# A lookup stage re-ordered on all engines: index chunks of 64 partitions, gate and up slices first, late weights last

## The chip, the cores and the metric

One Trainium2 chip, eight cores, one launch. Two cores share a batch element: each gets all 1024 tokens of it and gives back half of them. The cores don't talk to each other. The metric is the device time of the slowest core in microseconds (us).

## The reference

Two transformer layers on x of shape (4, 1024, 256), float32. What matters here is layer 0:

```python
xn = _layernorm(x, axis=-1)
x = x + attn0(xn) + ffn0(xn)
# attn0: h = layernorm(xn)*g+b; query, keys, values = lin(h, Wq/Wk/Wv)
#   qw = exp(lin(query, Wqa, bqa)*scale); qw = qw/cumsum(qw, axis=1); pooled_query = cumsum(qw*query, axis=1)
#   mixed = pooled_query*keys; the same again with Wka; then pooled_keys*values
# ffn0: w = lut[idx] for gate, up and down (lut has 16 entries, idx is int32)
#   h = silu(x @ gate.T) * (x @ up.T); out = h @ down.T
```

Layer 1 is a 16-head softmax attention beside a mixture of eight experts; the change does not touch its code.

## The kernel before, in words

Layer 0 cannot multiply before its feed-forward weights exist: 16-entry lookups have to turn some 4300 columns of indices on 128 partitions into float weights. This is the **lookup stage**. The columns are cut into nine slices (`LOOKUPS`, lines 156 to 161): six slices of gate and up weights (five of 464 columns, one of 432) and three of down weights (512 columns each), in the order gate-up 0, gate-up 1, down, gate-up 2, gate-up 3, down, and so on. A slice takes four steps ("quads"). In each, VectorE (DVE) compares the indices, spread in four copies over the partitions, with four table entries (`masks`, line 721; a 128 x 4n bf16 mask), and TensorE (PE) makes 12 small matmuls of the mask with the table in three bf16 parts (`look_up`, line 423). Then ScalarE (ACT) copies the slice out of PSUM rounded to the high part (`keep`, line 587) and VectorE subtracts it for the low part (`keep_low`, line 729). Slice i uses PSUM bank i modulo 4, and a slice waits for the `keep_low` of the slice four before it.

The indices reach this form by a round trip, in five **chunks** (`CHUNKS`, line 171: slice 0 alone, then pairs). SyncE (SP) issues all DMAs on one queue. `load_raw` (line 309) brings the int32 indices into SBUF, two DMAs for a slice, one for each half of the 128 partitions; ACT converts a chunk to bf16 (`convert`, line 582); `store_rows` (line 318) writes it to HBM, rows of 32 partitions; `load_indices` (line 322) reads it back, each HBM row four times, one DMA for a chunk. `store_rows` waits for the conversion, `load_indices` for the store, and all that is queued behind them on SP waits as well.

Between the lookup steps the program has other work, in an order written out by hand for each engine: the layer norm (`normalise`, line 605), eight transposes of the normalised tokens (`turn`, line 438, placed by `TURNS`) with their splits into high and low part (`turned_high`, `turned_low`), the split of the five attention weights (`weight_high`, `weight_low`, `bias_of`, and on PE `bias_of_norm`), four query projections (`QUERIES`), their split (`split_high`, `split_low`) and four second projections (`SECONDS`) with their exponentials. After slice 8 PE goes on with `gate_and_up`, whose first call uses two of the four lookup banks and waits for `keep_low` of slice 7. VectorE goes on with `sum_up` (a scan), `reciprocal` and `product`. A slice's place in this order is its number `(i, step)`:

```python
TURNS = {(0, 3): [(0, 0), (0, 1), (0, 2), (0, 3)], (2, 1): [(1, 0)], (2, 2): [(1, 1)], (2, 3): [(1, 2), (1, 3)]}
QUERIES = {(2, 3): [0, 1, 2, 3]}
SECONDS = {(3, 1): [0], (3, 3): [1], (4, 3): [2, 3]}
```

GpSimd (POOL) builds constants in the first 14 us and then waits for the first scan (`times`, line 384). Once all 36 masks are made, SP loads layer 1's weights (`load_ahead`, line 110): the query, key and value weights and the router first, then gate and up, which take the place of the indices.

Of the kernel before, what the change touches and what calls it, by code (L numbers as in the profile page):

```python
# [79 lines left out]
def build(nc, a, out):  # L80
    with ExitStack() as whole:
# [40 lines left out]
        idx_rows = [nc.dram_tensor(f"idx_rows{c}", [QUARTER, 4 * n], BF16) for c, n in enumerate(CHUNK_COLS)]  # L122
        with ExitStack() as layer0:
            run_layer0(nc, a, idx_rows, raw["qkv"], layer0, sem, x_sb, order, ident, mean, var, rstd, shift, (stats, pair), eps_col, routing,
                       region, load_ahead)
# [31 lines left out]
LOOKUPS = []  # L157
for _c in range(C0):
    LOOKUPS.append((4 * sum(F0C[:_c]), 4 * F0C[_c]))
    if _c % 2:  # L160
        LOOKUPS.append((GU0 + (_c - 1) * D, 2 * D))
# [9 lines left out]
CHUNKS = [(0,), (1, 2), (3, 4), (5, 6), (7, 8)]  # L171
# [23 lines left out]
def run_layer0(nc, a, idx_rows, spare_sb, scope, sem, x_sb, order, ident, mean, var, rstd, shift, stat_raw, eps_col, routing, region,  # L195
               load_ahead):
# [6 lines left out]
    def indices(c):  # L203
# [70 lines left out]
    def raw_arrived(c):  # L274

        return raw_idx_in[c % 2], 2 * 16 * sum(len(CHUNKS[k]) for k in range(c % 2, c + 1, 2))
# [4 lines left out]
    def indices_arrived(c):  # L281
        return idx_in[c % 2], 16 * (c // 2 + 1)
# [15 lines left out]
    TURNS = {(0, 3): [(0, 0), (0, 1), (0, 2), (0, 3)], (2, 1): [(1, 0)], (2, 2): [(1, 1)], (2, 3): [(1, 2), (1, 3)]}  # L298
    QUERIES = {(2, 3): [0, 1, 2, 3]}
# [1681 lines left out]
```

## Time and profile before

| what | us |
|---|---|
| median of 3 runs | 388.81 (388.53 to 389.16) |
| the profiled execution | 381.68 |
| its span on the slowest core (core 5) | 379.7 |
| spans of the eight cores | 376.2 to 379.7 |
| PE, VectorE, ACT, POOL busy | 317.0, 252.9, 188.1, 126.5 |

The span is from the first to the last instruction of one core; 1.98 us of the profiled execution lie around it. Busy time of PE is modelled from pipelined matmuls. Times of single instructions below are from core 5, counted from the span's start.

### The profile page before, as it was taken

To read this page: it belongs to the slowest core of one execution; us is meant where nothing else is said; L and a number is where in the kernel's file an instruction comes from. 1 tells how busy PE (TensorE), PEld (TensorE's weight loads), DVE (VectorE), ACT (ScalarE), POOL (GpSimd) and SP (SyncE) were. 2 spreads that over 40 slices of the span, in tenths; PEclk is the share of its full clock that TensorE was granted. 3 is DMA by queue.
4 is the path that set the end of the run, shared out by engine and by line. 5 is a ranking of instruction groups with operands and counts; after the bars stand their busy time and mean duration, and the time that the engine had idled before them with its cause. 6 is when DMAs were issued, how large, how long until landed. Compare 5 with 4: busy or idle time off the path is not lost.

```text
span 379.7 us, 5454 instructions; the slowest of 8 cores (376.2 to 379.7 us)
## 1 busy us (share of the span) xinstructions
PE 317.0 (83%) x1979; PEld 199.3 (52%) x1979; DVE 252.9 (67%) x400; ACT 188.1 (50%) x335; POOL 126.5 (33%) x128
## 2 busy tenths in 40 slices
PE   0078969796998997958994989989899999998975
PEld 0043735464776786856973867777523323322224
DVE  3567735889979599373579576777698888850004
ACT  2295742331344511437574424424477777787671
POOL 8400000038626453406975658646301001010000
PEclk9998988899699898996989899999999999999999
DMA  4976281059000000007059992000000000000001
GB/s 87 254 195 185 52 237 58 2 148 293 24 0 0 2 1 3 0 9 210 0 180 195 176 183 45 0 2 0 1 2 1 3 0 4 0 1 3 0 0 57
DMA packets 21608, 24.79 MB, mean 65 GB/s; under 512 B 3774, under 2 KB 18766, under 8 KB 21582
## 3 DMA queue, kind: packets, MB, share of 16 engines
q1 hardware_dynamic: 21582, 24.44, 26.5%
q8 instruction: 16, 0.26, 0.3%
q14 instruction: 10, 0.08, 0.1%
HBM read 20.41 MB, written 3.98 MB: 64 GB/s over the span
## 4 chain that ended last, share of the span: by engine, by line
PE 37%; DVE 7%; ACT 4%; POOL 4%; issue 2%; DMA 1%; ACTq 0%; DVEq 0%; POOLq 0%
PE ps L1432 8%; PE ps L1414 7%; PE ps L1422 5%; PE ps L1344 2%; PE ps L53 2%; PE ps L54 2%; PE ps L55 2%; POOL k_stack L1272 2%; PE ps L1389 2%; PE ps L1393 2%; PE ps L1391 2%; ACT parts L1608 2%; ACT parts L1624 1%; DVE half_max L1727 1%; DVE equal L1764 1%
## 5 line engine op out<-in xcount | busy, mean ns | idle before, releaser
L1608 ACT ACTIVATE parts<-ps 128x512 f32<-128x512 f32 x128 | 65.8, 600 | 23.2 <-PE ps L1414 23.2
L1817 DVE TENSOR_REDUCE half_max<-ps 128x1 f32<-128x512 f32 x90 | 56.0, 682 | 8.2 <-PE ps L1422 8.0
L433 PE MATMUL ps<-mask,table 128*32 128x464 bf16 (+2 forms) x432 | 30.7, 441 | 26.4 <-DVE mask L726 26.3
L1414 PE MATMUL ps<-q_stack,k_stack 99*128 99x512 bf16 x128 | 45.3, 382 | 4.6 <-ACT parts L1608 3.2
L388 POOL TENSOR_TENSOR stage<-stage 128x512 f32<-128x512 f32 x8 | 14.7, 1856 | 72.1 <-DVE stage L776 72.1
L433 PEld LDWEIGHTS ps<-mask,table 128*32 128x32 bf16 x432 | 11.9, 111 | 42.3 <-issue 24.8
L1432 PE MATMUL ps<-parts,v_sb 128*32 128x512 f32 x256 | 34.1, 605 | 0.1
L1727 DVE TENSOR_REDUCE half_max<-ps 128x1 f32<-128x512 f32 x38 | 26.1, 687 | 12.1 <-PE ps L1344 12.1
L1422 PE MATMUL ps<-k_stack,q_stack 96*128 96x512 bf16 x90 | 33.7, 380 | 0.4 <-DVE half_max L1817 0.4
L1414 PEld LDWEIGHTS ps<-q_stack,k_stack 99*128 99x128 bf16 x128 | 11.7, 97 | 39.2 <-ACT parts L1608 24.7
L53 PE MATMUL ps<-xt_hi,gu_hi 128*128 128x512 f32 (+2 forms) x56 | 27.8, 496 | 2.7 <-DVE qkv L1748 2.7
L787 DVE RECIPROCAL stage<-stage 128x512 f32<-128x512 f32 x8 | 26.7, 3342 | 0.0
L726 DVE TENSOR_SCALAR mask<-region,entry 128x1856 bf16<-128x1856 bf16 (+2 forms) x36 | 23.7, 710 | 4.3 <-PE ps L433 2.5
L53 PE MATMUL ps<-xt_hi,f_hi 128*116 128x512 f32 (+1 forms) x48 | 20.3, 424 | 4.5 <-DVE hid L768 4.5
L381 POOL TENSOR_TENSOR hid_lo<-hid,hid_hi 116x512 fp32r<-116x512 f32 (+1 forms) x12 | 16.3, 1361 | 21.4 <-ACT hid_hi L652 21.4
L54 PE MATMUL ps<-xt_hi,gu_lo 128*128 128x512 f32 (+2 forms) x56 | 22.1, 395 | 0.0
L1254 POOL TENSOR_TENSOR m_parts<-neg_max,zeros 128x16 bf16<-128x16 f32 x4 | 0.9, 220 | 63.6 <-DVE neg_max L1813 63.6
L55 PE MATMUL ps<-xt_lo,gu_hi 128*128 128x512 f32 (+2 forms) x56 | 22.0, 393 | 0.0
L1235 POOL TENSOR_TENSOR hid_parts<-qkv,hid_parts 128x512 fp32r<-128x512 f32 (+1 forms) x13 | 17.2, 1321 | 13.3 <-ACT hid_parts L1601 13.3
L1824 DVE RECIPROCAL inv<-ps 128x16 f32<-128x16 f32 x4 | 1.0, 258 | 30.9 <-PE ps L1441 30.9
L54 PE MATMUL ps<-xt_hi,f_lo 128*116 128x512 f32 (+1 forms) x48 | 20.0, 417 | 0.0
L55 PE MATMUL ps<-xt_lo,f_hi 128*116 128x512 f32 (+1 forms) x48 | 19.8, 414 | 0.0
(239 smaller groups left out, 775.3 us busy)
## 6 DMA issues: line engine op xcount, KB each, us to landing
k_stack<-k_parts SPq DMA_DIRECT2D x24, 128.0 KB, 5.0
region<-idx_rows SPq DMA_DIRECT2D x2, 976.0 KB, 8.4
k_parts<-parts SPq DMA_DIRECT2D x4, 384.0 KB, 2.6
q_stack<-q_parts SPq DMA_DIRECT2D x24, 64.0 KB, 5.0
region<-in_gate_w SPq DMA_DIRECT2D x2, 704.0 KB, 8.9
region<-in_up_w SPq DMA_DIRECT2D x2, 704.0 KB, 7.1
dn<-in_down_w SPq DMA_DIRECT2D x1, 1408.0 KB, 9.4
x_sb<-in_x SPq DMA_DIRECT2D x2, 512.0 KB, 6.2
```

Of the source, the lines that this page charges most:

```text
L53: pe.matmul(out, w_hi, x_hi, start=first, stop=False, skip_group_check=True)
L54: pe.matmul(out, w_lo, x_hi, start=False, stop=False, skip_group_check=True)
L55: return pe.matmul(out, w_hi, x_lo, start=False, stop=last, skip_group_check=True)
L433: ins = pe.matmul(ps[j * QUARTER:(j + 1) * QUARTER, i % LOOK_BANKS, 0:cols], table[:, r, quad, :], mask[:, n % MASKS, j, 0:cols], start=(q ...
L726: dve.tensor_scalar(mask[:, m % MASKS, :, 0:n], indices(c)[:, :, lo:lo + n], entry[:, quad:quad + 1], None, ALU.is_equal).then_inc(mask_ok, 1)
L787: dve.reciprocal(sums[:, u, :], sums[:, u, :]).then_inc(recip_ok, 1)
L1414: pe.matmul(ps[:, n % 3, :], k_stack[hg][0:ROWS + PART, j, s * P:(s + 1) * P], q_stack[hg][0:ROWS + PART, j, :], start=True, stop=True).th ...
L1422: pe.matmul(ps[:, max_bank(g, u), :], q_stack[g][0:ROWS, j, qt * P:(qt + 1) * P], k_stack[g][0:ROWS, j, kh * BLK:(kh + 1) * BLK], start=Tr ...
L1432: ins = pe.matmul(o_ps[32 * j:32 * j + VW, :], v_sb[:, s, h, :], probs[:, s % 2, j, :], start=(s == 0), stop=(s == KT - 1))
L1608: act.activation(probs[:, s % 2, j, :], ps[:, (HG * t + j) % 3, :], ACT.Exp, scale=1.0 / HD ** 0.5).then_inc(exp_ok, 1)
L1727: dve.tensor_reduce(half_max[:, u // HU, u % HU:u % HU + 1], misc, AX.X, ALU.max, negate=True).then_inc(first_reduced, 1)
L1817: dve.tensor_reduce(half_max[:, g % 2, u:u + 1], ps[:, max_bank(g, u), :], AX.X, ALU.max, negate=True).then_inc(reduced, 1)
```

## The change

Chunks: six in place of five, with the slices in flat order (six of gate and up, then three of down), so that a chunk is one run of columns. Raw indices of a chunk come with one DMA onto 64 partitions, both halves side by side, and stay so through the conversion and the store; `load_indices` is two DMAs for a chunk. The small tables are loaded behind the first two chunks. Conversions move ahead of `keep`, projections and splits; the weights Wk, Wka and Wv are loaded behind all indices into the place of the layer-1 query, key and value weights, whose load moves behind those of gate and up; their preparation on PE, ACT and VectorE moves behind slice 8.

```diff
-LOOKUPS = []                      # gate-up, gate-up, down, ...
+LOOKUPS = [(4 * sum(F0C[:c]), 4 * F0C[c]) for c in range(C0)] + [(GU0 + c * D, 2 * D) for c in range(0, C0, 2)]
-CHUNKS = [(0,), (1, 2), (3, 4), (5, 6), (7, 8)]
+CHUNKS = [(0,), (1, 2), (3, 4), (5, 6), (7,), (8,)]
-idx_rows [QUARTER, 4 * n]
+idx_rows [HALF_P, 2 * n]
@@ sync
-            for i in CHUNKS[c]:
...
-                for h in range(2):
-                    sp.dma_start(raw_idx[c][halves[h], at:at + n], a["idx"][0:HALF_P, h, lo:lo + n])
+            sp.dma_start(raw_idx[c].rearrange("p (h f) -> p h f", h=2), a["idx"][0:HALF_P, :, lo:lo + CHUNK_COLS[c]])
-            sp.dma_start(idx_rows[c].ap().rearrange("r (j f) -> j r f", j=4), row_idx[c])
+            sp.dma_start(idx_rows[c].ap(), row_idx[c])
+            for q in range(2):
+                rows = idx_rows[c].ap()[q * QUARTER:(q + 1) * QUARTER, :]
+                copies = rows.rearrange("r (e f) -> r e f", e=1).broadcast_to([QUARTER, 4, n])
...
         load_indices(0)
         store_rows(1)
         load_raw(2)
+        load_indices(1)
+        load_raw(3)
+        store_rows(2)
         load ln_g, ln_b, Wq, Wqa with their biases
-        load_indices(1)
-        store_rows(2)
-        load_raw(3)
+        load_indices(2)
         load_raw(4)
-        load_indices(2)
         store_rows(3)
+        load_raw(5)
         store_rows(4)
+        load_indices(3)
+        store_rows(5)
+        load_indices(4)
+        load_indices(5)
         load_weights(("k", "ka", "v"), w_in)
-        load_indices(3)
-        load_indices(4)
@@ tensor
-TURNS = {(0, 3): [(0, 0), (0, 1), (0, 2), (0, 3)], (2, 1): [(1, 0)], (2, 2): [(1, 1)], (2, 3): [(1, 2), (1, 3)]}
-QUERIES = {(2, 3): [0, 1, 2, 3]}
-SECONDS = {(3, 1): [0], (3, 3): [1], (4, 3): [2, 3]}
+TURNS = {(0, 3): [(0, 0), (0, 1), (0, 2), (0, 3)], (1, 1): [(1, 0)], (1, 3): [(1, 1)], (2, 1): [(1, 2)],
+         (2, 3): [(1, 3)]}
+QUERIES = {(3, 1): [0, 1], (3, 3): [2, 3]}
+SECONDS = {(4, 1): [0, 1], (5, 1): [2], (5, 3): [3]}
 bias_of_norm(WQ): from between the first transposes to behind (2, 3), and waits for all eight turned_low
 bias_of_norm(WK), bias_of_norm(WV): from (6, 1) to behind slice 8
@@ scalar, the order after normalise(0)
+ keep 0, convert 2, 4 turned_high, normalise(1), convert 3, keep 1, 2 turned_high, keep 2, 2 turned_high,
+ weight_high WQ and WQA, convert 4, convert 5, queries and split_high, keep 3, queries, exponentials with
+ split_high, keep 4, keep 5, exponentials, keep 6, 7, 8, weight_high WK, WKA, WV, silu
@@ vector, the order after the masks of slice 0
+ keep_low 0, 4 turned_low, masks 1, masks 2 (2 steps), 2 turned_low, keep_low 1, masks 2, 2 turned_low,
+ keep_low 2, masks 3 (2), bias and weight_low WQ and WQA, masks 3, masks 4 (2), 2 split_low, keep_low 3,
+ masks 4, masks 5 (1), 2 split_low, keep_low 4, masks 5, masks 6 (2), keep_low 5, masks 6, sum_up twice,
+ masks 7 (2), keep_low 6, masks 7, masks 8 (2), keep_low 7, masks 8, keep_low 8, bias and weight_low
+ WK, WKA, WV, reciprocal, product, ...
```

## Rows read from the trace of the kernel before

**Rows 1.** The page: the span, and the busy time of the engines.

```profile
span 379.7 us, 5454 instructions; the slowest of 8 cores (376.2 to 379.7 us)
...
PE 317.0 (83%) x1979; PEld 199.3 (52%) x1979; DVE 252.9 (67%) x400; ACT 188.1 (50%) x335; POOL 126.5 (33%) x128
```

**Rows 2.** Windows; columns: stretch, length, busy of five engines, PE clock, DMA share, GB/s.

```profile
17.44:82.50 65.06, 54.49 (x554) 30.97 (x555) 43.68 (x82) 34.23 (x60) 1.26 (x1) 0.90 0.46 123
...
55.20:60.40 5.20, 5.14 (x30) 2.94 (x31) 3.99 (x7) 0.56 (x1) 0.00 (x0) 0.50 0.59 197
71.10:74.30 3.20, 3.20 (x36) 1.38 (x40) 3.20 (x6) 0.00 (x0) 0.00 (x0) 0.50 0.02 5
```

**Rows 3.** Timeline of VectorE; start, duration, engine, line, tiles; idle before in brackets.

```profile
24.27 0.64 DVE L732 TENSOR_TENSOR f_lo<-ps,f_hi 128x464 fp32r<-128x464 f32 x1 [3.31 <-ACT f_hi L591]
...
28.99 3.87 DVE L726 TENSOR_SCALAR mask<-region,entry 128x1856 bf16<-128x1856 bf16 x6
...
52.76 1.29 DVE L762 TENSOR_TENSOR c_lo<-stage,c_hi 128x512 fp32r<-128x512 f32 x2 [5.00 <-ACT c_hi L633]
...
57.01 1.42 DVE L726 TENSOR_SCALAR mask<-region,entry 128x2048 bf16<-128x2048 bf16 x2 [1.19 <-DMA region<-idx_rows]
...
82.50 3.35 DVE L787 RECIPROCAL stage<-stage 128x512 f32<-128x512 f32 x1
```

**Rows 4.** Timeline of PE: three starts, of which two follow a wait.

```profile
62.04 3.95 PE L433 MATMUL ps<-mask,table 128*32 128x512 bf16 x72
...
71.09 5.25 PE L433 MATMUL ps<-mask,table 128*32 128x432 bf16 x72 [1.93 <-DVE mask L726]
...
95.76 0.75 PE L53 MATMUL ps<-xt_hi,f_hi 128*116 128x512 f32 x1 [4.51 <-DVE hid L768]
```

**Rows 5.** Timeline of PE: two matmuls of a projection, one behind the other.

```profile
39.23 0.39 PE L54 MATMUL ps<-xt_hi,w_lo 128*128 128x512 f32 x1
...
39.47 0.39 PE L55 MATMUL ps<-xt_lo,w_hi 128*128 128x512 f32 x1
```

**Rows 6.** Groups by shape, VectorE, 17 to 82.5 us: count, busy us, mean ns.

```profile
L726 DVE TENSOR_SCALAR mask<-region,entry 128x1856 bf16<-128x1856 bf16 x20 | 13.0, 697 | 3.1 <-PE ps L433 2.5 <-DMA region<-idx_rows 0.5
L726 DVE TENSOR_SCALAR mask<-region,entry 128x2048 bf16<-128x2048 bf16 x12 | 8.5, 747 | 1.2 <-DMA region<-idx_rows 1.2
L756 DVE TENSOR_TENSOR xt_lo<-ps,xt_hi 128x512 fp32r<-128x512 f32 x8 | 5.3, 686 | 2.0 <-ACT xt_hi L617 2.0
...
L776 DVE TENSOR_TENSOR_SCAN stage<-one,stage 128x512 f32<-128x512 f32 x2 | 2.4, 1214 | 0.0
```

**Rows 7.** Groups by shape, ACT, 0 to 80 us: the shortest and the longest conversion.

```profile
L585 ACT ACTIVATE qkv<-stage 128x976 bf16<-128x976 int32 x1 | 1.0, 1016 | 2.4 <-DMA stage<-in_idx 2.4
...
L585 ACT ACTIVATE qkv<-stage 128x464 bf16<-128x464 int32 x1 | 0.6, 589 | 4.2 <-DMA stage<-in_idx 4.2
```

**Rows 8.** Timeline of SP's DMA issues: start, time to issue, tiles.

```profile
6.91 0.67 SPq L320 DMA_DIRECT2D idx_rows<-qkv  x1
...
11.02 0.61 SPq L328 DMA_DIRECT2D region<-idx_rows  x1
...
12.30 2.77 SPq L315 DMA_DIRECT2D stage<-in_idx  x4
...
19.44 0.57 SPq L328 DMA_DIRECT2D region<-idx_rows  x1
...
48.67 3.09 SPq L328 DMA_DIRECT2D region<-idx_rows  x2
```

**Rows 9.** The page's DMA issues: count, size, us from issue to landing.

```profile
region<-idx_rows SPq DMA_DIRECT2D x2, 976.0 KB, 8.4
```

**Rows 10.** Windows: a stretch in which a 244 KB store of rows runs alone.

```profile
42.90:43.90 1.00, 1.00 (x5) 0.78 (x5) 0.52 (x1) 1.00 (x2) 0.00 (x0) 1.00 0.26 100
```

**Rows 11.** Timeline of VectorE: a scan beside a POOL product, and one alone.

```profile
92.82 2.21 DVE L798 TENSOR_TENSOR_SCAN stage<-one,stage 128x512 f32<-128x512 f32 x1
...
98.80 1.15 DVE L798 TENSOR_TENSOR_SCAN stage<-one,stage 128x512 f32<-128x512 f32 x1
```

More of the change, by code:

```diff
@@ L274, in raw_arrived @@
     def raw_arrived(c):
-        return raw_idx_in[c % 2], 2 * 16 * sum(len(CHUNKS[k]) for k in range(c % 2, c + 1, 2))
+        return raw_idx_in[c % 2], 16 * (c // 2 + 1)
     def rows_stored(c):
@@ L662, in _ @@
         normalise(0)
+        keep(0)
         convert(2)
-        keep(0)
-        for t in range(2 * KD - 1):
+        for t in range(2 * KD):
             turned_high(0, t)
+        normalise(1)
+        convert(3)
+        keep(1)
+        for t in range(KD):
+            turned_high(1, t)
+        keep(2)
+        for t in range(KD, 2 * KD):
+            turned_high(1, t)
         weight_high(WQ)
@@ L669, in _ @@
         weight_high(WQA)
-        turned_high(0, 2 * KD - 1)
-        normalise(1)
-        keep(1)
-        turned_high(1, 0)
-        turned_high(1, 1)
-        convert(3)
-        keep(2)
-        turned_high(1, 2)
-        turned_high(1, 3)
+        convert(4)
+        convert(5)
         act.wait_ge(bias_ok, 2)
@@ L698, in _ @@
         weight_high(WV)
-        keep(6)
-        keep(7)
-        keep(8)
         silu_of(0)
@@ L856, in _ @@
         keep_low(0)
-        for t in range(2 * KD - 1):
+        for t in range(2 * KD):
             turned_low(0, t)
+        dve.wait_ge(*indices_arrived(1))
+        masks(1, range(QUADS))
+        masks(2, (0, 1))
+        for t in range(KD):
+            turned_low(1, t)
+        keep_low(1)
+        masks(2, (2, 3))
+        for t in range(KD, 2 * KD):
+            turned_low(1, t)
+        keep_low(2)
+        dve.wait_ge(*indices_arrived(2))
+        masks(3, (0, 1))
         dve.wait_ge(w_first_in, 6 * 16)
@@ L863, in _ @@
         weight_low(WQA)
[L864 to L872 removed]
+        masks(3, (2, 3))
+        masks(4, (0, 1))
         for c in range(KD):
             split_low(0, 0, c)
[L875 to L879 removed]
         keep_low(3)
@@ L882, in _ @@
         dve.wait_ge(*indices_arrived(3))
-        masks(5, (0, 1))
+        masks(5, (0,))
+        for c in range(KD):
+            split_low(0, 1, c)
         keep_low(4)
-        masks(5, (2, 3))
+        masks(5, (1, 2, 3))
         masks(6, (0, 1))
@@ L888, in _ @@
         masks(6, (2, 3))
+        for c in range(KD):
+            sum_up(0, 0, c)
+        dve.wait_ge(*indices_arrived(4))
+        masks(7, (0, 1))
+        keep_low(6)
+        masks(7, (2, 3))
+        dve.wait_ge(*indices_arrived(5))
+        masks(8, (0, 1))
+        keep_low(7)
+        masks(8, (2, 3))
+        keep_low(8)
         dve.wait_ge(w_in, 6 * 16)
```

135 lines of the change are left out of this document (60 added, 75 removed).

## The prediction

> **What bounds the kernel now.** I read the page first: PE is the busiest engine, at 83% of the span [rows 1], but that is a mean over stages. The windows give the lookup stage by itself: from the first mask at 17.44 us to the first reciprocal at 82.50 us [rows 3] VectorE is busy 43.7 of 65.1 us and PE 54.5 [rows 2]. Neither is full: they take turns waiting. The timeline of VectorE shows where: 3.31 us for the first `keep`, 5.00 us for the split of the second queries, 1.19 us for indices [rows 3]. The timeline of PE shows the other side: 1.93 us for a mask ahead of 71.09 us [rows 4], and PE's clock is at its lower level, 1.2 GHz, behind such waits: granted 0.50 from 55.2 to 60.4 us and from 71.1 to 74.3 us [rows 2].
>
> What the stage hands on is VectorE's position. From 82.50 us on VectorE runs without a gap through its reciprocals of 3.35 us [rows 3], and PE, which arrives early, waits 4.51 us for it until 95.76 us [rows 4]. So the end moves by what VectorE gains at the first reciprocal; a gain of PE alone is lost in that wait. Behind it nothing is tied to a fixed time, so I let the whole shift reach the end.
>
> **The change part by part.** The work of VectorE in the stage stays the same: 36 masks, nine `keep_low`, eight `turned_low`, four `split_low`, the weights, two scans. Wk, Wka and Wv move from the middle to behind slice 8, and the two scans from there to ahead of slice 7's masks: at 1.21 us each [rows 6] they take about what the weights give back. What can change is idle time, 65.1 - 43.7 = 21.4 us [rows 2]. I walk the new order through all engines at the durations of the rows.
>
> *Start of the stage.* Chunk 0's raw indices are first on SP instead of third, with one DMA in place of two. An issue takes 0.6 to 0.7 us (four took 2.77) [rows 8], so they land about 1 us earlier. The conversion is wider: 928 columns on 64 partitions. From 589 ns at 464 columns and 1016 at 976 [rows 7] a column costs 0.83 ns: 0.98 us, 0.4 more. x is issued 0.6 us earlier, and the statistics with it. The first mask starts near 16.9 us, 0.5 earlier. The small tables come later, but in front of the statistics VectorE has spare time.
>
> *Conversions.* All six: 0.98 + 1.76 + 1.76 + 1.78 + 1.06 + 1.06 = 8.4 us of ACT against about 4.6 now, by the same slope [rows 7]. `convert(2)`, 1.8 us, stands behind `keep(0)` and ahead of the first `turned_high`, where VectorE waits for it. `keep(0)` itself comes earlier, since a conversion leaves its front, but the first `turned_low` falls near 25.1 us. Without the weights of the query between them, the masks of slice 1 start near 27.8 us instead of 28.99 [rows 3]: 1.2 us earlier.
>
> *Do indices come in time?* Rows of 32 partitions in four pieces were stored with a DMA share of 0.26 at 100 GB/s [rows 10], a quarter of the engines. The new store has 64 whole rows. The Trainium skill (DMA: Bandwidth & Descriptors, "Why a DMA increments its semaphore by 16 and not by 1") says the count of engines is the largest up to 16 that divides the slowest dimension of both sides: four with the old pattern, 16 with the new one; by that rule the trace agrees, and a store would shrink by some 2 us. My sum doesn't need it. Chunk 1 was requested at 19.44 us [rows 8]; it now goes ahead of Wq and Wqa and, at 8.4 us to landing [rows 9], arrives by 27.8 us with the old store too. That leaves it on the edge; any gain of the new store gives it slack. `load_indices` issues twice, 7 more issues of 0.6 us in all, but `load_raw` issues 12 fewer: SP gains 3 us, hidden either way.
>
> *Slices 1 to 3.* `normalise(1)` and `convert(3)` hold ACT to 32.7 us, so VectorE waits 2.3 us for the turned tokens near 32, and PE stands about 2 us near 38 us for the last ones, as the query's bias now waits for all eight `turned_low`. VectorE starts the masks of slice 3 near 41.0 us, PE the first query projection near 43.3 us, where it now has begun before 39.23 [rows 5]. PE is then the bound: a projection is six matmuls 0.24 us apart [rows 5], 1.4 us; a lookup step 3.95/6 = 0.66 us [rows 4]. With four first and two second projections and six steps between them PE runs full to 55.8 us, and the wait of 5.00 us on VectorE shrinks to 3.1 us near 52.
>
> *Chunk 3.* Its load stands on SP behind `store_rows(4)`, which waits for `convert(4)`, which stands on ACT behind the query's weights: 44.5 us, plus 8.4 us [rows 9] = 52.9 us at worst (now 48.67 [rows 8] and 57.01 [rows 3]). The one mask that needs it lies in front of a split that can't start before 54.7 us, so 1.2 us of slack are left.
>
> *Slices 5 to 8.* VectorE takes up the masks of slice 5 at 57.3 us, and from there it is nearly full: 15 masks of 0.62 to 0.70 us (the durations of 0.70 and 0.75 overlap by 50 ns [rows 6]) are 10.3 us, four `keep_low` of 0.64 to 0.69 [rows 3, 6] 2.7, two scans with their carries 2.6, waits for PE and ACT 2.2: `keep_low(8)` ends at 75.1 us. Wk, Wka and Wv then wait for PE's biases and take 2.6 us: the reciprocal starts at 78.4 us. Wk, Wka, Wv themselves land near 59 us and are hidden by 15 us of lookups. The layer-1 weights start 4 us earlier, the query part last, hidden by the rest of layer 0.
>
> The walk has PE at 2.4 GHz except over slice 1. It has three more waits near 2 us, of the size behind which the rows show the lower clock [rows 2, 4]. One of them in the chain, ahead of the second projection of unit 2 near 58 us, costs half of a stretch like the 3.2 us [rows 2], 1.6 us. Price of the scans' move: POOL's two products start under the masks of slice 7. A scan that started beside a POOL product took 2.21 us against 1.15 alone [rows 11], so each can hold a mask by up to 1.06 us; the bounds are 0 and 2.1, and nothing in the trace has a mask there. I take 0, as the mask writes bf16 and the scan float32 and only one row speaks for the delay. The sum: 82.5 - (78.4 + 1.6) = 2.5 us earlier.
>
> The sum is made against the profiled 381.68 us, of which 379.7 are the span: 379.2 us. The median of the runs is 7.1 us above the profiled execution; I take the same difference off: 388.81 - 2.5 = 386.3 us.
>
> **The rivals.**
>
> *Chunk 3 comes late (slower).* The place is SP's queue: `load_indices(3)` behind `store_rows(4)` behind `convert(4)`, behind the weights of the query, behind the last `turned_low`. If slices 1 and 2 run at the lower clock, eight steps of 0.66 us take twice that, 5.3 us more, of which some 4 us are not covered. Then chunk 3 lands at 56.9 us, where it does today, but VectorE still has two of its four splits and the masks of four slices to do, and PE two projections behind them. From the slack of 1.2 us on each microsecond counts: 2.8 us, and with the 1.6 us of clock the reciprocal starts at 78.4 + 2.8 + 1.6 + 1.2 (PE's two projections at the lower clock) = 84.0 us: 1.5 us slower, 390.3 us. For it: a mean clock of 0.90 over 65.1 us is 13 us at the lower level, of which the two stretches hold only 8.4 [rows 2]; the rest lies elsewhere in the stage. Against: I have slice 1 at that clock in the walk already.
>
> *The masks are held by POOL (no change).* A mask may lose more than the scan did, as it moves 1856 elements a partition in 0.65 us [rows 6] where the scan moves 512 in 1.15 [rows 11], and so may use more of what POOL uses. With 2.1 us lost on the full stretch of VectorE the gain is 0.4 us: 388.4 us. The Trainium skill (SBUF — State Buffer, "Who interferes with whom") says that VectorE in its two-port modes and GpSimd exclude each other for a whole instruction; the rows agree as to the scan, and no row shows it for a mask.
>
> *PE stays at 2.4 GHz (more).* Then the 1.6 us stay: 4.1 us, 384.7 us. For it: waits of 2 us are as short as the one that the rows show ahead of a low clock, 1.93 us [rows 4].
>
> *The 64 partitions are slow to fill.* Each old raw load already went to 64 partitions and the two halves followed one another, so there is little to lose; a conversion that misses its data by 1 us costs at most that 1 us, inside the range. The Trainium skill (SBUF — State Buffer, "Door 1: The DMA port swizzle") says that 64 partitions reach only half of the ports and half the rate; by the 27 GB/s of a port that it states, an estimate is that loads of 464 to 944 KB take 1 to 2 us longer than on 128 partitions; that is no difference to the 64 of before.
>
> **How the numbers follow.** A measurement of this kernel can tell about 0.2%, 0.8 us, from no change. My forecast of 2.5 us has 0.54 (own range 1 to 4 us gained, 384.8 to 387.8), PE at full clock 0.16, masks held by POOL 0.12, chunk 3 late 0.18. Faster is 0.54 + 0.16 = 0.70, same 0.12, slower 0.18. The range takes the full-clock case with 2 us more for index arrivals and PE waits that I set too late, and the late chunk without its worst part: 382.7 to 390.0 us.
>
> **What would show it.** In the changed profile: first mask near 16.9 us, masks of slice 1 near 27.8, first query projection near 43.3, `keep_low(8)` ending between 75 and 77, the first reciprocal near 80 instead of 82.5; conversions of 1.75 us; a store with a DMA share well over 0.26. Wrong if the masks of slice 5 wait for indices beyond 54.7 us, if a mask beside POOL takes over 1 us, or if PE's wait of 4.51 us is not the place that takes up the difference.

## The result, and the profile after

The kernel after the change takes 390.03 us (median of 20 runs, 387.44 to 393.3), the kernel before 387.14 us (20 runs, 380.79 to 399.9) in the same measurement: 2.9 us or 0.75% by the medians. The ratio is 1.0185, 95% interval 1.0152 to 1.0217. The forecast was 386.3 us and faster. It came out slower, and the median lies just above the upper end of the range, 390.0 us.

The profiled execution takes 388.21 us, of which 386.3 us are the span of its slowest core, core 1. A ratio is taken over the fast runs alone, and of the kernel before these are mostly runs without any core at a lower clock (20 runs from 380.79 us up), of which the kernel after has almost none (from 387.44 us up), so a ratio mixes the length of the stage with the share of such cores. Cores fall into two groups: full-clock cores (mean granted clock 0.93 or more), and cores that are granted 0.81 from some 85 us on and take about 8 us longer. As the slowest core counts, one such core gives the longer time. So two numbers are followed here: the start of the first reciprocal, where the lookup stage hands over, as the median over eight cores; and the span of full-clock cores against those of the kernel before on the same chip.

The page of the kernel after, span and busy times, against [rows 1]:

```profile
span 386.3 us, 5453 instructions; the slowest of 8 cores (378.8 to 386.3 us)
PE 326.5 (85%) x1979; PEld 209.0 (54%) x1979; DVE 255.0 (66%) x400; ACT 192.3 (50%) x336; POOL 126.2 (33%) x128
```

VectorE is busy 2.1 us more than before, PE 9.5 us. Windows of the kernel after on core 1: the lookup stage, two stretches behind PE's wait at the query's bias, and one behind a later wait; columns as in [rows 2]:

```profile
17.78:83.35 65.57, 51.04 (x548) 28.27 (x549) 45.28 (x82) 35.99 (x60) 3.88 (x2) 0.95 0.45 117
42.00:44.00 2.00, 1.96 (x25) 1.10 (x28) 1.69 (x5) 1.50 (x4) 0.00 (x0) 0.67 0.00 0
44.00:46.00 2.00, 2.00 (x15) 1.05 (x8) 2.00 (x5) 1.93 (x2) 0.00 (x0) 0.50 0.00 1
60.00:64.00 4.00, 3.23 (x42) 1.82 (x42) 3.19 (x6) 0.00 (x0) 0.00 (x0) 1.00 0.01 4
```

On the slowest cores the stage is about as long as before (65.6 against 65.1 us [rows 2]) although PE's mean clock in it rose from 0.90 to 0.95: the gain of the clock was spent elsewhere. By the medians over eight cores it grew, from 63.1 us (18.05 to 81.14) to 65.7 (17.44 to 83.17). VectorE's timeline on core 1 shows where, against [rows 3]:

```profile
17.78 0.70 DVE L742 TENSOR_SCALAR mask<-region,entry 128x1856 bf16<-128x1856 bf16 x1 [0.82 <-DMA region<-idx_rows]
...
28.27 3.14 DVE L742 TENSOR_SCALAR mask<-region,entry 128x1856 bf16<-128x1856 bf16 x5
...
34.99 1.29 DVE L772 TENSOR_TENSOR xt_lo<-ps,xt_hi 128x512 fp32r<-128x512 f32 x2 [2.71 <-ACT xt_hi L634]
...
41.76 1.31 DVE L742 TENSOR_SCALAR mask<-region,entry 128x1856 bf16<-128x1856 bf16 x2
...
53.57 0.67 DVE L742 TENSOR_SCALAR mask<-region,entry 128x1728 bf16<-128x1728 bf16 x1 [1.23 <-PE ps L452]
57.80 0.69 DVE L778 TENSOR_TENSOR c_lo<-stage,c_hi 128x512 fp32r<-128x512 f32 x1 [3.56 <-ACT c_hi L650]
...
60.05 3.14 DVE L742 TENSOR_SCALAR mask<-region,entry 128x1728 bf16<-128x1728 bf16 x5
64.91 0.61 DVE L748 TENSOR_TENSOR f_lo<-ps,f_hi 128x432 fp32r<-128x432 f32 x1 [1.72 <-ACT f_hi L608]
65.44 1.41 DVE L742 TENSOR_SCALAR mask<-region,entry 128x2048 bf16<-128x2048 bf16 x2
66.76 1.22 DVE L794 TENSOR_TENSOR_SCAN stage<-one,stage 128x512 f32<-128x512 f32 x1
...
68.08 1.21 DVE L794 TENSOR_TENSOR_SCAN stage<-one,stage 128x512 f32<-128x512 f32 x1
...
69.41 3.17 DVE L742 TENSOR_SCALAR mask<-region,entry 128x2048 bf16<-128x2048 bf16 x2
...
79.65 0.69 DVE L748 TENSOR_TENSOR f_lo<-ps,f_hi 128x512 fp32r<-128x512 f32 x1 [1.57 <-ACT f_hi L608]
80.95 0.16 DVE L767 TENSOR_TENSOR bias<-ps,b_raw 128x2 f32<-128x2 f32 x1 [0.61 <-PE ps L479]
...
83.35 3.35 DVE L805 RECIPROCAL stage<-stage 128x512 f32<-128x512 f32 x1
```

Compare the group at 65.44 with the one at 69.41: the same instruction, shape and count (x2), 1.41 us and 3.17 us. What lies beside the second is in POOL's timeline of the same core, the two products that the first scan releases:

```profile
68.16 3.88 POOL L406 TENSOR_TENSOR stage<-stage 128x512 f32<-128x512 f32 x2 [54.37 <-DVE stage L794]
```

The second scan, which began 0.08 us before the first product, kept its 1.21 us; the masks, which began while a product ran, did not keep theirs.

PE's timeline on core 1 has the other loss. Behind a wait, 24 lookup matmuls take 2.37 us that take 1.36 a little later, and the first matmuls of the projection start 0.60, 0.43 and 0.36 us apart, which are 0.23 to 0.24 us apart at full clock [rows 5]. At the end stands the wait of [rows 4]:

```profile
41.44 1.02 PE L479 MATMUL ps<-ln_b,stage 128*128 128x1 f32 x8 [1.98 <-DVE xt_lo L772]
42.51 2.37 PE L452 MATMUL ps<-mask,table 128*32 128x464 bf16 x24
44.80 0.80 PE L53 MATMUL ps<-xt_hi,w_hi 128*128 128x512 f32 x1
45.40 0.63 PE L54 MATMUL ps<-xt_hi,w_lo 128*128 128x512 f32 x1
45.83 0.53 PE L55 MATMUL ps<-xt_lo,w_hi 128*128 128x512 f32 x1
46.19 0.39 PE L53 MATMUL ps<-xt_hi,w_hi 128*128 128x512 f32 x1
...
48.38 1.36 PE L452 MATMUL ps<-mask,table 128*32 128x464 bf16 x24
...
60.77 0.73 PE L452 MATMUL ps<-mask,table 128*32 128x432 bf16 x12 [1.89 <-DVE mask L742]
...
96.64 0.51 PE L53 MATMUL ps<-xt_hi,f_hi 128*116 128x512 f32 x1 [2.10 <-DVE hid L784]
```

Together the slow stretch costs 1.0 us on the lookups and 0.7 on the projection, 1.7 us. Behind the wait of 1.89 us ahead of 60.77 the granted clock stayed at 1.00.

The handover works as the prediction says: the reciprocal starts 0.85 us later than in [rows 3] and the product of PE behind it 0.88 us later than in [rows 4]. Up to there the slowest cores of the two profiles differ by less than 1 us; the rest of their difference of 6.6 us in span arises behind it. Windows of the kernel after for 85 to 245 us, first core 1, then core 4:

```profile
core 1: us, PE busy (x) PEld busy (x) DVE busy (x) ACT busy (x) POOL busy (x), PEclk, DMA share, GB/s
85.00:245.00 160.00, 146.01 (x695) 122.08 (x694) 112.94 (x155) 63.39 (x106) 87.39 (x68) 0.78 0.40 81
...
core 4: us, PE busy (x) PEld busy (x) DVE busy (x) ACT busy (x) POOL busy (x), PEclk, DMA share, GB/s
85.00:245.00 160.00, 138.87 (x729) 113.76 (x728) 118.08 (x163) 66.01 (x112) 91.62 (x72) 0.94 0.33 77
```

Core 1 works at a mean granted 0.78 in this stretch (a steady 0.81 with short falls to 0.50), core 4 at 0.94. In the same time core 4 starts 34 matmuls more. The spans follow: 385.0 to 386.3 us on cores 0, 1, 6 and 7, 378.8 to 379.8 on the other four. In the profiled execution of the kernel before no core is of the slower kind.

### The profile page after: what moved, and what is told of

Its sections match the earlier page's. It is cut to its first block, busy times and chain, and to the rows that moved or that the text cites. A ratio compares the mean times of both kernels' runs of the same rounds, so it can differ in the third digit from the quotient of the medians.

```text
span 386.3 us, 5453 instructions; the slowest of 8 cores (378.8 to 386.3 us)
## 1 busy us (share of the span) xinstructions
PE 326.5 (85%) x1979; PEld 209.0 (54%) x1979; DVE 255.0 (66%) x400; ACT 192.3 (50%) x336; POOL 126.2 (33%) x128
## 4 chain that ended last, share of the span: by engine, by line
PE 43%; DVE 7%; ACT 3%; issue 1%; DMA 1%; ACTq 0%
PE ps L1451 8%; PE ps L1433 7%; PE ps L1441 5%; PE ps L53 4%; PE ps L54 3%; PE ps L55 3%; PE ps L1363 2%; PE ps L1408 2%; PE ps L1412 2%; PE ps L1410 2%; ACT parts L1627 2%; DMA q_stack<-m_rows 1%; DVE half_max L1746 1%; PE ps L1316 1%; PE ps L1460 1%
## 5 line engine op out<-in xcount | busy, mean ns | idle before, releaser
L452 PE MATMUL ps<-mask,table 128*32 128x464 bf16 (+2 forms) x432 | 28.6, 410 | 30.3 <-DVE mask L742 30.3
L452 PEld LDWEIGHTS ps<-mask,table 128*32 128x32 bf16 x432 | 10.6, 104 | 45.5 <-issue 22.6
L53 PE MATMUL ps<-xt_hi,gu_hi 128*128 128x512 f32 (+2 forms) x56 | 29.6, 529 | 0.0
L742 DVE TENSOR_SCALAR mask<-region,entry 128x1856 bf16<-128x1856 bf16 (+2 forms) x36 | 25.5, 757 | 2.2 <-PE ps L452 1.4
L54 PE MATMUL ps<-xt_hi,gu_lo 128*128 128x512 f32 (+2 forms) x56 | 23.5, 419 | 0.0
L55 PE MATMUL ps<-xt_lo,gu_hi 128*128 128x512 f32 (+2 forms) x56 | 23.4, 417 | 0.0
L53 PE MATMUL ps<-xt_hi,f_hi 128*116 128x512 f32 (+1 forms) x48 | 21.3, 444 | 2.1 <-DVE hid L784 2.1
L55 PE MATMUL ps<-xt_lo,f_hi 128*116 128x512 f32 (+1 forms) x48 | 21.1, 439 | 0.0
L54 PE MATMUL ps<-xt_hi,f_lo 128*116 128x512 f32 (+1 forms) x48 | 20.9, 436 | 0.0
```

The lines of the kernel that those rows point to most:

```text
L53: pe.matmul(out, w_hi, x_hi, start=first, stop=False, skip_group_check=True)
L54: pe.matmul(out, w_lo, x_hi, start=False, stop=False, skip_group_check=True)
L55: return pe.matmul(out, w_hi, x_lo, start=False, stop=last, skip_group_check=True)
L452: ins = pe.matmul(ps[rows, i % LOOK_BANKS, 0:cols], table[:, r, quad, :], mask[:, n % MASKS, 2 * q + h, 0:cols], start=(quad == 0 and r == 0),
L742: dve.tensor_scalar(mask[:, m % MASKS, :, 0:n], indices(c)[:, :, lo:lo + n], entry[:, quad:quad + 1], None, ALU.is_equal).then_inc(mask_ok, 1)
```

## Experiments

The kernels of e1 to e4, of e5 to e8, of e9 to e11 and of e12 to e15 were each timed side by side on one chip with the kernel before. The record numbers these chips 1, 14, 9 and again 1. "Stage" is the median over eight cores of the first reciprocal's start (81.14 us before, 83.17 us after), from one profiled execution each. For the kernel after it came out as 83.17, 83.66 and 84.01 in three executions, so a step of less than 1 us in it is not shown by it alone. "Full clock" is the median span of full-clock cores minus that of the kernel before on the same chip, with the 95% interval from resampling whole runs. "At 0.81" is the share of cores in all runs with a mean clock under 0.93, with that of the kernel before beside it in brackets; up to 0.08 of a row's cores are lower still (mean under 0.88), and are counted with them. The letters of theories in the expectations hold within e1 to e4, e5 to e11 and e12 to e15; each is named by its mechanism.

| run | chip | median, us | ratio, interval | stage | full clock | at 0.81 |
|---|---|---|---|---|---|---|
| e1 | 1 | 390.4 | 1.0061 (1.0030 to 1.0091) | 83.66 | +1.80 (1.10 to 2.60) | 0.65 (0.57) |
| e2 | 1 | 389.42 | 1.0056 (1.0020 to 1.0092) | 81.53 | +0.15 (-0.65 to 1.15) | 0.62 (0.57) |
| e3 | 1 | 383.67 | 0.9843 (0.9790 to 0.9896) | 82.16 | +1.00 (-0.35 to 1.70) | 0.12 (0.57) |
| e4 | 1 | 386.24 | 0.9860 (0.9832 to 0.9889) | 82.26 | +1.50 (0.30 to 2.70) | 0.16 (0.57) |
| e5 | 14 | 389.27 | 1.0151 (1.0069 to 1.0233) | 80.92 | -0.75 (-1.55 to -0.05) | 0.65 (0.49) |
| e6 | 14 | 389.33 | 1.0020 (0.9843 to 1.0198) | 82.50 | +1.70 (0.95 to 2.40) | 0.54 (0.49) |
| e7 | 14 | 384.97 | 0.9901 (0.9863 to 0.9939) | 83.91 | +3.65 (3.00 to 4.25) | 0.05 (0.49) |
| e8 | 14 | 390.74 | 1.0033 (1.0004 to 1.0062) | 83.97 | +2.55 (1.75 to 3.25) | 0.60 (0.49) |
| e9 | 9 | 385.67 | 1.0020 (0.9989 to 1.0051) | 81.75 | +0.25 (-0.45 to 0.50) | 0.21 (0.06) |
| e10 | 9 | 382.92 | 1.0004 (0.9981 to 1.0026) | 82.06 | +0.70 (0.20 to 1.00) | 0.04 (0.06) |
| e11 | 9 | 381.91 | 0.9984 (0.9965 to 1.0002) | 82.45 | +0.15 (-0.40 to 0.70) | 0.06 (0.06) |
| e12 | 1 | 390.85 | 1.0117 (1.0024 to 1.0210) | 84.01 | +2.15 (1.35 to 3.40) | 0.46 (0.47) |
| e13 | 1 | 390.52 | 1.0121 (1.0024 to 1.0218) | 84.66 | +2.70 (1.65 to 3.60) | 0.61 (0.47) |
| e14 | 1 | 389.23 | 1.0079 (1.0021 to 1.0137) | 80.20 | -1.70 (-2.35 to -0.50) | 0.46 (0.47) |
| e15 | 1 | 388.23 | none given | 81.19 | -1.30 (-1.90 to -0.15) | 0.36 (0.47) |

**e1, the kernel after again** (no edit).

> The changed kernel itself, timed beside the one before on one chip, to have the clock and the span of every core for both. Theory A (the lookup stage itself is longer): cores with a mean clock of 0.945 or more take 379.5 us, some 2 to 3 us over the same cores of before, and the first reciprocal starts near 83.3 us where the kernel before has a median of 81.1. Theory B (the stage is no longer, and only the clock granted behind it costs): such cores are within 0.5 us of before, and the first reciprocal starts by 81.5 us.

The stage and the full-clock cores repeat the loss of 2 us, and the ratio is 1.006 here, not 1.0185. What the first measurement has beyond 0.6% is not the stage; it points to the mix of cores in the runs that are compared.

**e2, POOL waits for all masks.** One wait ahead of its first product:

```diff
+        wait(pool, mask_ok, NL * QUADS)
         times(0, 0)
```

> The changed kernel, with the first product of POOL held back until all 36 masks are made. Theory A1 (POOL holds the masks): the two masks of slice 7 behind the scans take 1.41 us instead of 3.17, the first reciprocal starts 1.0 to 1.8 us earlier than 83.3, and the time falls by 1 to 2 us against the changed kernel. Rival (the masks are late because TensorE frees their buffers late): the pair of masks stays near 3.2 us, and the time is the same within 0.5 us.

Timelines of VectorE and POOL on core 4 of this kernel:

```profile
69.12 1.41 DVE L743 TENSOR_SCALAR mask<-region,entry 128x2048 bf16<-128x2048 bf16 x2
...
77.61 0.69 DVE L749 TENSOR_TENSOR f_lo<-ps,f_hi 128x512 fp32r<-128x512 f32 x1 [1.57 <-ACT f_hi L609]
...
81.31 3.35 DVE L806 RECIPROCAL stage<-stage 128x512 f32<-128x512 f32 x1
```

```profile
76.18 2.50 POOL L406 TENSOR_TENSOR stage<-stage 128x512 f32<-128x512 f32 x2 [62.39 <-DVE mask L743]
```

The masks that took 3.17 us take 1.41 us once the products are elsewhere, and the stage is 2.1 us shorter than e1's. POOL gains too: 2.50 us for its two products in place of 3.88. Delaying them costs nothing here: they end at 78.68 us, and the reciprocal starts at 81.31. The theory that POOL holds the masks is shown.

**e3, only the scans moved.** The kernel before, with its two scans ahead of the masks of slice 7:

```diff
+        dve.wait_ge(constants, 2)
+        dve.wait_ge(w_lo_ok, 5)
+        for c in range(KD):
+            sum_up(0, 0, c)
         dve.wait_ge(*indices_arrived(4))
         masks(7, (0, 1))
...
-        dve.wait_ge(constants, 2)
         keep_low(8)
-        for c in range(KD):
-            sum_up(0, 0, c)
```

> The kernel before, with only the two first scans moved ahead of the masks of slice 7, behind the weights. Theory A1: a pair of masks takes about 3.2 us beside POOL's two products instead of 1.4, and as the scans themselves only change places, the kernel is slower than before by 1 to 2 us. Rival: masks take their 0.65 to 0.70 us and the time is that of before within 0.5 us, or faster by up to 1 us because the scans fill the waits of VectorE.

VectorE on core 4:

```profile
71.00 3.00 DVE L726 TENSOR_SCALAR mask<-region,entry 128x1728 bf16<-128x1728 bf16 x2
73.93 0.63 DVE L732 TENSOR_TENSOR f_lo<-ps,f_hi 128x464 fp32r<-128x464 f32 x1
74.48 2.56 DVE L726 TENSOR_SCALAR mask<-region,entry 128x1728 bf16<-128x1728 bf16 x4
```

Two masks beside POOL take 3.00 us, four without it 2.56. The mechanism is the same in the other kernel: the stage ends 1.0 us later. That its median is the lowest of e1 to e4, against the expectation, goes with the share of cores at the lower clock, 0.12 against 0.57.

**e4, the late weights inside.** The bias matmuls back to behind (6, 3), `weight_high` ahead of `keep(7)`, VectorE's part ahead of `keep_low(7)`:

```diff
+                if (i, step) == (6, 3):
+                    bias_of_norm(WK)
+                    bias_of_norm(WV)
```

> The changed kernel, with the preparation of Wk, Wka and Wv (biases on TensorE, rounding on ScalarE, rest on VectorE) taken back inside the lookups, between the masks of slice 8. Theory A2 (behind slice 8 the preparation is a chain over three engines that nothing fills: keep_low(8) ends at 80.3 us, the reciprocal starts at 83.35): the reciprocal starts 1 to 2.5 us earlier, and the time falls by as much. Rival (it only takes the place of other waits): within 0.5 us of the changed kernel.

The stage is 1.4 us shorter than e1's: between `keep_low(8)` and the reciprocal now lies nothing, but `keep_low(8)` itself starts later, since VectorE's 2.4 us moved ahead of it. By this order only the wait for PE and part of the work are saved; no run separates the two. On full-clock cores the difference to e1, 0.3 us, is within the intervals.

**e5, e2 and e4 together.**

> The changed kernel with both: POOL's first product held until all masks are made, and Wk, Wka and Wv prepared inside the lookups. Theory A (the two losses stand one behind the other on VectorE): alone they moved the median of the first reciprocal by 1.9 us (83.7 to 81.5) and by 1.2 us (83.5 to 82.3), so together it starts near 80.3 us, 0.8 us ahead of the kernel before, and cores with a mean clock over 0.93 take 377 us. Rival (one hides the other): 81.3 us or later.

With 80.92 us the stage is level with the kernel before, and full-clock cores are 0.75 us ahead of it. The share of cores at 0.81 did not fall, and the median stays where it was.

**e6, the query's bias early.** PE takes the bias at (2, 1) behind four `turned_low` instead of eight, VectorE the masks of slice 3 ahead of the last ones:

```diff
-                pe.wait_ge(x_lo_ok, 4 * KD)
+                pe.wait_ge(x_lo_ok, 2 * KD)
-                if (i, step) == (2, 3):
+                if (i, step) == (2, 1):
                     bias_of_norm(WQ)
```

> The changed kernel, with the query's bias on TensorE at step (2, 1), where it waits for four turned_low in place of eight, and two masks of slice 3 ahead of the last turned_low. Theory C (TensorE's wait of 1.98 us near 41.4 us and the low granted clock from 42.5 to 46 us behind it are what put the masks of slice 5 at 60 us): the wait is gone or shorter than 1 us, the first query projection starts 1.5 to 2.5 us earlier, and the first reciprocal 1.5 to 3 us earlier, at 80.5 to 82.0 us. Rival (VectorE and not TensorE sets that part): the reciprocal stays within 0.5 us of 83.4 us.

PE on core 4:

```profile
41.50 0.47 PE L53 MATMUL ps<-xt_hi,w_hi 128*128 128x512 f32 x1 [2.03 <-DVE bias L765]
...
43.18 0.63 PE L53 MATMUL ps<-xt_hi,w_hi 128*128 128x512 f32 x1
43.61 0.63 PE L54 MATMUL ps<-xt_hi,w_lo 128*128 128x512 f32 x1
```

In the median over cores the first projection starts at 42.5 us instead of 44.1, but a wait of 2.03 us stands ahead of it here, now for the bias itself, and the lower clock follows again (0.43 us from one matmul to the next). The stage gains some 0.7 to 1.5 us against the three executions of the kernel after. So the wait was moved, not removed.

**e7, PE waits ahead of gate and up.**

```diff
         bias_of_norm(WV)
+        pe.wait_ge(w_lo_ok, 5)
         gate_and_up(0)
```

> The changed kernel, with TensorE waiting at the end of the lookups until VectorE has Wk, Wka and Wv split: 2.4 us of idle TensorE added ahead of the gate and up matmuls, nothing taken away. Theory D (on many cores a granted clock of 0.81 holds from about 85 us to 245 us, in kernels that enter the gate and up matmuls at full clock behind 30 us at full clock; e3 and e4, which enter them at 0.50, had it on 12 and 16% of their cores, against 57 to 65% of the others): the clock at the entrance is 0.50, under 30% of the cores have the 0.81, and the median falls by 3 to 6 us below e1's 390.4 although work is only delayed. Rival (the share of such cores drifts with the chip and not with the kernel): the share stays at 45% or more, and the median is 0 to 2 us above 390.4.

Windows of core 4 around the entrance of `gate_and_up`:

```profile
80.00:84.00 4.00, 1.36 (x10) 1.23 (x10) 3.39 (x10) 3.51 (x6) 0.00 (x0) 0.96 0.96 248
84.00:88.00 4.00, 4.00 (x13) 2.90 (x11) 2.76 (x1) 0.60 (x1) 1.09 (x1) 0.62 0.96 255
```

PE idles 2.6 of 4 us and then starts at 0.62. Full-clock cores lose 3.65 us to the kernel before, and yet the median is some 5 us below those of the kernel after in the other measurements, as only 0.05 of the cores are at 0.81. This made an idle PE ahead of gate and up my theory of the share.

**e8, the store in four pieces as before.**

```diff
-            sp.dma_start(idx_rows[c].ap(), row_idx[c])
+            sp.dma_start(idx_rows[c].ap().rearrange("(j r) f -> j r f", j=4), row_idx[c])
```

> The changed kernel, with the rows of indices stored through the old pattern, four pieces of 16 partitions with the pieces as slowest dimension. By the prediction's reading a store then has a DMA share near 0.25 and a landing about 2 us later, and the indices of chunk 1 are requested later than 17.9 us by 1 to 2 us; nothing waits for that: the masks of slice 1 start at the same time within 0.5 us and the time is the same within 1 us. Rival (indices are on the path): the masks of slice 1 start later by 1 to 2 us and the time rises by 1 us or more.

Stage (83.97) and full-clock cores (+2.55) are as for the kernel after in its three measurements. Chunk 1 is requested at 17.88 us on core 1 of the kernel after and at 18.89 here, but on core 5 at 18.66 and 18.39: no difference beyond that of cores. The pattern of the store is hidden by the loads beside it. How fast the new pattern is alone, no run here shows, since no large store of the kernel after runs without loads beside it.

**e9, e10, e11: does the theory of e7 carry over?** e9 is the kernel before with PE waiting for the first scan ahead of `gate_and_up`. e10 and e11 have the edits of e2, e4 and e6 together and one wait: e10 for the last `keep_low`, e11 for POOL's second product. The diff shows the three in this order.

```diff
+        pe.wait_ge(sums_ok, 1)
         gate_and_up(0)
...
+        pe.wait_ge(kept_lo, NL)
         gate_and_up(0)
...
+        pe.wait_ge(times_ok, 2)
         gate_and_up(0)
```

> The kernel before, with one wait added and nothing else: TensorE holds the gate and up matmuls until the first scan is done, which leaves it idle for some 2.6 us. Theory D (an idle TensorE ahead of the gate and up matmuls keeps most cores from the granted clock of 0.81 behind them): the share of such cores falls from about 50% to under 20%, and the median falls by 3 to 6 us below that of the kernel before, to 383 to 386 us, while cores without it stay at 377 to 378.5. Rival (what e7 showed belongs to the changed kernel's order, or to a drift of the chip): the share stays over 35% and the median is the same or up to 2 us above.

> The changed kernel with e5 and e6 together, and TensorE waiting ahead of the gate and up matmuls for keep_low(8), some 1.4 us idle. Theory A with C: the first reciprocal starts near 80 us (median), and cores without the 0.81 take 375.5 to 377 us. Theory D: 1.4 us of idle TensorE is less than in e7; if the granted clock falls to 0.50 at the entrance, under 25% of the cores have the 0.81 and the median is near 382; if it stays at 1.00 there, the share is 50% or more and the median near 388.

> As e10, but TensorE waits for POOL's second product, some 2.7 us idle. Theory D: the clock at the entrance is 0.50, under 20% of the cores have the 0.81, cores without it take 376.5 to 378.5 us, and the median is 381 to 383 us, below both kernels and below e7's 384.97. Rival (the share does not follow the idle time): 40% or more of the cores have it, and the median stays at 387 to 390.

On this chip the kernel before has only 0.06 of its cores at 0.81, and 382.74 us. e9 has 0.21, more, not less, and its profile shows PE idle for 2.63 us ahead of gate and up on all eight cores, as in e7 (2.64 us). An idle PE alone does not lower the share. But on seven of e9's cores the granted clock stayed at 1.00 behind the wait, where in e7 it was 0.50 to 0.61 over the next 4 us on all eight. e10 and e11 are as good as the kernel before, no better, and their low shares prove nothing where that of the kernel before is low too.

PE on core 1 of e9:

```profile
78.97 0.49 PE L53 MATMUL ps<-xt_hi,f_hi 128*116 128x512 f32 x1 [2.63 <-DVE stage L777]
```

**e12 to e15, kernel or chip?** e12 is the kernel after; e13 the same with e10's wait; e14 the three edits without a wait; e15 is e11 again.

> The kernel after itself, again, beside the kernels of this call on one chip. Both theories: cores at full clock take 379.3 us (2 us over the kernel before's 377.4). Theory C (which cores show the granted clock of 0.81 from 85 us on depends on what PE does on its way into gate and up): over half of its cores show it, whatever the chip, and the ratio is 1.01 to 1.02. Rival (it depends on the chip alone): its share of such cores is that of the kernel before on this chip, and the ratio is 1.005.

> The kernel after, with PE's gate and up waiting for the last keep_low, some 1.4 us in place of the 2.4 us of the wait for the late weights; nothing else changed. Theory C: the wait, not what it waits for, changes the share of cores at 0.81, so this one also falls to under 0.2 beside over 0.5 of the kernel after, and the median falls by 3 to 5 us, although cores at full clock lose up to 1 us (380 us). Rival: the share is as that of the kernel after on this chip, and the time 0 to 1 us longer.

> The kernel after with three edits (POOL's first product waits for all masks, preparation of the late weights back inside the lookups, the query's bias early) and no wait of PE. By the sum of the single edits the first reciprocal starts at 80.5 to 82.0 us and cores at full clock take 377 to 378 us. Theory C: without the wait some half of the cores show 0.81, and the median is 385 us or more; rival: its share is that of the kernels beside it.

> The same three edits with PE waiting for POOL's second product, on another chip than before. Cores at full clock 377.7 us as before. Theory C: share of cores at 0.81 under 0.15, so on a chip where the kernel before shows it on half of its cores this one is 4 to 6 us faster (ratio 0.985 to 0.99), and equal to it where that kernel shows none. Rival: share and ratio as those of the kernel before, 0.998 to 1.002.

Beside each other the kernel before, the kernel after and e14 show 0.47, 0.46 and 0.46. e13 shows 0.61, but it is no test of an idle PE: the last `keep_low` was done before PE arrived, and on none of its eight cores does PE wait there. PE on core 4 of e13:

```profile
78.89 1.95 PE L479 MATMUL ps<-ln_b,qkv 128*128 128x1 f32 x16
80.70 0.47 PE L53 MATMUL ps<-xt_hi,f_hi 128*116 128x512 f32 x1
```

e15's wait is short as well, 0.54 to 0.83 us. What e7 left as a theory, that a low clock at the entrance of gate and up keeps a core from 0.81, can be read in e5's profile instead. Windows of its cores 3 and 1, around the entrance at 79.51 and 79.31 us:

```profile
76.00:80.00 4.00, 3.17 (x26) 1.21 (x27) 1.44 (x3) 0.36 (x1) 2.42 (x2) 0.57 0.30 60
...
76.00:80.00 4.00, 2.11 (x27) 1.04 (x28) 2.50 (x5) 0.56 (x1) 1.36 (x2) 1.00 0.00 0
```

Core 3 enters at 0.57 and is one of the cores at 0.81 behind (span 385.1 us); core 1 enters at 1.00 and is not (375.0 us). So this theory fails too.

What e12 to e15 do settle is the stage. VectorE on core 4 of e14:

```profile
67.22 1.41 DVE L745 TENSOR_SCALAR mask<-region,entry 128x2048 bf16<-128x2048 bf16 x2
...
78.50 0.69 DVE L751 TENSOR_TENSOR f_lo<-ps,f_hi 128x512 fp32r<-128x512 f32 x1 [2.31 <-ACT f_hi L611]
79.11 3.34 DVE L808 RECIPROCAL stage<-stage 128x512 f32<-128x512 f32 x1
```

The three edits move the stage's end from 84.01 to 80.20 us beside each other, 3.8 us, and full-clock cores from 379.85 to 376.00, 3.85 us: what the stage gains reaches the end undiminished. The same three edits gave 82.06 and 82.45 us in e10 and e11 and 81.19 in e15, with waits of PE behind the lookups, so their size is 2 to 4 us rather than 3.8. Against the kernel before e14 is 1.7 us ahead on full-clock cores. It does not reach the metric: cores at 0.81 take 386.35 us in e14 and 385.75 in the kernel before (+0.6, interval -0.25 to 1.55), nearly every run here has such a core, and the medians are 389.23 and 388.98 us. The ratios under 1 in the table, e3, e4 and e7, are of versions whose full-clock cores are 1.0 to 3.65 us slower than the kernel before; they come from a low share of cores at 0.81, none was measured a second time, and none reaches 2%.

## Why the prediction was wrong, by its steps

The frame held: VectorE's first reciprocal sets the time, and its shift reaches the end one to one (e14). The walk's value for it, 80.0 us, did not; on core 1 it came at 83.35. The step of the sum that failed is the price of the scans' move, POOL beside the masks, which was put at nothing; a base that was one core's own and two waits that were taken too short added to it. By stations, in us:

| station | walk | measured |
|---|---|---|
| first mask | 16.9 | 17.78 |
| masks of slice 1 | 27.8 | 28.27 |
| masks of slice 3 | 41.0 | 41.76 |
| first query projection | 43.3 | 44.80 |
| rest of slice 5's masks | 57.3 | 60.05 |
| `keep_low(8)` ends | 75.1 | 80.34 |
| first reciprocal | 78.4 + 1.6 | 83.35 |

- **Start, conversions, indices: right in the main.** The first mask was expected 0.5 us earlier and is 0.6 earlier in the median over cores (18.05 to 17.44); its time of 17.78 on core 1 is 0.9 us behind the walk's 16.9, which was reckoned from core 5. A conversion of 1856 columns took 1.75 us as worked out. The load of chunk 3 was issued at 45.47 us, 1 us later than in the walk, and no mask of slice 5 waited for indices; the wait there, 1.23 us, is for PE. The rival "chunk 3 comes late" had the right sign and did not happen. That chunks fill only 64 partitions cost nothing that the stations show.
- **"I take 0, as the mask writes bf16 and the scan float32": the step that failed.** The two products of POOL cost the masks 3.17 - 1.41 = 1.76 us, inside the bounds of 0 and 2.1 that the prediction gave, and e2 gives 1.65 to 2.1 us back by removing them. The rival "the masks are held by POOL" was right in its mechanism; even its full price would have left a gain of 0.4 us, so it does not explain the sign alone. The row of the scan, 2.21 us beside a product and 1.15 alone [rows 11], was the nearest one and should have been taken; the type was no reason against it. The price is not paid in every order of starts: the second scan of the kernel after, which began 0.08 us before a product, took 1.21 us. The Trainium skill (SBUF — State Buffer, "Who interferes with whom") says that VectorE in a two-port mode and GpSimd exclude each other for a whole instruction; the masks of the kernel after agree, with 1.76 us. "The rows agree as to the scan" in the prediction says more than its row: that shows a longer scan beside a product, not in which mode it ran.
- **PE around the first projection: right in size by luck.** The wait ahead of the bias was in the walk, about 2 us, and is 1.98. What was missed is its place: the lower level of 1.2 GHz (granted 0.50) follows right there and costs 1.7 us. The walk took 1.6 us for such a stretch near 58 us, behind another wait; there the clock stayed at 1.00. Of the 2.75 us by which the rest of slice 5's masks came too late, 1.7 are this stretch, 0.8 were lost by the masks of slice 3, and 0.3 were not traced.
- **Waits of the last slices mis-sized.** The three waits of VectorE for `keep` between 60 and 80 us are 1.72, 0.24 and 1.57 us, 3.5 together, against 2.2 taken. From slice 5's masks to the end of `keep_low(8)` it was 20.3 us instead of 17.8: 1.76 for POOL, 1.3 for these waits, and 0.6 less for the work.
- **The late weights: right in size.** 3.3 us from the end of `keep_low(8)` to the reciprocal were expected, and 3.0 measured.
- **"The sum: 82.5 - ...": the base.** 82.50 us is core 5, the slowest of the profile, at the lower clock in the two stretches that [rows 2] show. The median core starts its reciprocal at 81.14, and core 4 of the kernel before, at 80.71, has full clock in the second stretch. Windows of that core, the same two stretches:

```profile
71.10:74.30 3.20, 2.81 (x56) 0.95 (x52) 3.12 (x6) 0.53 (x1) 0.00 (x0) 1.00 0.02 5
55.20:60.40 5.20, 5.04 (x33) 3.39 (x34) 4.01 (x7) 1.25 (x2) 0.00 (x0) 0.67 0.61 202
```

  So 1.36 us of the forecast gain was one core's lot, not the kernel's.

The terms close: a gain of 2.5 us became a loss of 2.0 us (81.14 to 83.17), 4.5 apart. The base is 1.36. Core 1 came 3.35 after the forecast 80.0, and is 0.18 later than the median, which leaves 3.2. The 3.35 are 2.75 - 1.6 up to slice 5, 2.5 behind it, and 0.3 back at the late weights. Only the POOL term of 1.76 was shown by taking it out (e2); the others are differences between the walk and one core's timeline.

Of the measured ratio of 1.0185 this accounts for 2 us, 0.5 to 0.6%, the ratio in e1; the medians of all runs lie 0.75% apart. The rest goes with the mix of cores granted 0.81, which the prediction had no term for ("nothing is tied to a fixed time, so I let the whole shift reach the end"); the clocks of the kernel before's runs in that first measurement are not on record, so this is argued and not shown. What decides the share of such cores stays open. For the kernel before it was 0.57, 0.49, 0.06 and 0.47 in the four measurements, the first and the last on chip 1. Kernels that differ in a few instructions, timed side by side, differ widely (0.57, 0.65 and 0.62 against 0.12 and 0.16 in e1 to e4; e7's 0.05 beside 0.49 to 0.65 in e5 to e8). The theory that PE idle ahead of gate and up lowers it was formed on e7 and fell on e9, and a low clock at the entrance does not do it either, by e5's profile. In 424 pairs of neighbours (0-1, 2-3, 4-5, 6-7) in which one core had a mean clock under 0.93, the other had it too, in every one: it comes to pairs of cores, so a share rests on half as many cases as there are cores.

## What to carry to other kernels

Before moving an instruction that releases another engine, ask what that engine starts and beside what: two scans moved ahead of masks released POOL products that held the masks 1.76 us, and one wait on POOL gave it back at no cost. A price that is bounded by one near row is to be taken from that row, not set to nothing because the types differ. Before a run with an added wait is read as a test, look in its profile whether the engine waited there at all. Take the base of a sum as the median over cores, and look for what a single core has of its own, such as a stretch at the lower clock.

## What the hardware showed that was not expected

- Two POOL products beside the masks took 3.88 us, behind them 2.50: both engines lose where they meet, POOL 1.4 us and VectorE 1.76.
- There is a third value of the granted clock. Beside 0.50 and 1.00, cores are granted a steady 0.81, broken only by short falls to 0.50, from some 85 to some 245 us; over that stretch such a core of the kernel after starts 695 matmuls where another starts 729, and its span is 5.2 to 7.5 us longer (385.0 to 386.3 against 378.8 to 379.8). It always held for both cores of a pair: in the profile of the kernel after for 0 and 1 and for 6 and 7, while 2 and 3, on the same die as 0 and 1, did not have it.
- Granted clock 0.50 followed waits of PE of 1.98 and 2.03 us (the kernel after, e6), and an idle stretch of 2.6 of 4 us (e7, 0.62). It did not follow waits of 1.89 us (the kernel after, granted 1.00 in 60 to 64 us) or of 2.63 us (e9, seven of eight cores).
